# Cross attention in a decoder layer: a new order of the score matmuls, the half transposes and the copies out of PSUM

## The chip, the cores and the metric

The kernel runs on one core of one Trainium2 chip. The metric is device microseconds for one execution of the whole program; lower is better. All data are float32; matmuls that need speed take operands as float32r, which are split by hand into a high and a low part so that the product keeps its accuracy.

## The reference

One decoder layer on two sequences of 256 tokens with 128 features: causal self attention, cross attention over 512 context tokens, and a gated block with grouped attention and eight experts, each followed by a layer norm. The change lies in the cross attention:

```python
xn = layer_norm(context); ln = layer_norm(x)          # 2 x 512 x 128, 2 x 256 x 128
q = ln @ Wq                                           # 16 heads of 64
k, v = split(concatenate([xn, ln], axis=1) @ Wkv)     # 768 keys per sequence
w = softmax(einsum('bhqd,bhkd->bhqk', q, k) / 8)      # 256 x 768 per head
out = einsum('bhqk,bhkd->bhqd', w, v) @ Wout
```

## The kernel before

**Steps.** The cross attention runs as 32 steps (`STEPS`): step s stands for one sequence b, one pair of heads c and one block of 128 queries i. Steps 0 to 15 are the first sequence, 16 to 31 the second. In each step the two heads of the pair (hh or u = 0 and 1) are worked on. The features of head 0 lie on partitions 0 to 63, those of head 1 on partitions 64 to 127, so a score matmul of head 0 uses rows 0 to 63 of the TensorE array alone and one of head 1 rows 64 to 127.

**TensorE** (`x_step`, called once per step). A phase per head: six score matmuls (`x_score`, L845 for 512 context keys and L847 for 256 own keys; high by high, low by high, high by low) into PSUM banks 0 and 1 (head 0) or 2 and 3 (head 1), and twelve half transposes (L858 in `x_turn`) of the normalized probabilities of the step two earlier. In phase 0 these are `x_upper`: they read queries 64 to 127, that is the row group that head 0's scores leave free. In phase 1 they are `x_lower`, on queries 0 to 63. The twelve go by key tiles of both heads: n = 0 to 5 belong to head 0 of that earlier step, 6 to 11 to head 1. In the kernel before, `TURNS` strews them behind the six scores of the phase (3, 1, 3, 1, 3, 1). After both phases `x_values(s - 3)` (L964) multiplies the probabilities of the step three earlier with V, 24 matmuls that use all 128 rows of the array.

**PSUM banks of the transposes.** Upper halves n = 0 to 7 go to bank 6, lower ones n = 0 to 7 to bank 4, and n = 8 to 11 of both to bank 5. Semaphore `s_tr` rises three times per step: when bank 6 is full, when bank 4 is full, when bank 5 is full. The banks are copied to `probsT` by ScalarE (L1420, one per step) and VectorE (L1882, two per step); `x_upper` and `x_lower` wait for the copies of the step before (`s_cpA`, `s_cpD`).

**The loop through the other engines.** VectorE takes the row maximum of each head's scores (`x_max`, L1873), ScalarE the exponential with the row sum (`x_exp`, L1410), VectorE the reciprocal of both sums (`x_recip`, L1888), and GpSimd (POOL) multiplies the probabilities (`x_norm`, L330, one per head). The scores of head hh in step s wait for the exponential of head hh in step s - 1 (`s_ex`), which frees their PSUM banks. Of the exponentials, that of head 0 waits for lower half transpose n = 5 of the step two earlier, that of head 1 for all of them, since they share a buffer of four slots.

**Side work in the loop.** In even steps up to 16 ScalarE rounds one pair of query heads of the second sequence (`q_high`, L1449) and GpSimd takes the rest (`q_low`, L336). Step 19 carries the output projection of the first sequence (`x_output`, L998), and steps 20 to 30 some work of the next block on VectorE and ScalarE; `SLOT` puts two transposes (L782) into step 24 and four matmuls (L790) into step 26, each at the end of phase 0.

**Order per iteration before.** ScalarE: exponential of head 0, copy of bank 5, exponential of head 1, `q_high`, `x_out`. VectorE: reciprocal of step s - 1, maximum of head 0, copy of bank 6, maximum of head 1, copy of bank 4, side work. Every engine takes its instructions in the order written.

Of the kernel before, what the change touches and what calls it, by code (L numbers as in the profile page):

```python
# [16 lines left out]
ACT = mybir.ActivationFunctionType  # L17
# [11 lines left out]
NP = XH // 2  # L29
# [16 lines left out]
def decoder_layer(nc, d_a, d_x, d_ctx, d_cols, d_wkv, d_wq, d_wout, d_g, d_we1, d_we2, d_be, d_out):  # L46
    ctx = ExitStack()
    with ctx:
# [44 lines left out]
        pT = at("probsT", 2 * 12 * P, F, o_sc + 12 * KB)  # L93
# [17 lines left out]
        def bank(n, a=0, b=512):  # L111
            return ps[:, n, a:b]
# [5 lines left out]
        def attn_buffers(tag, o_qst, o_kst, o_vp, o_pt, o_ots, o_otok, o_ott, o_qs, o_ks, o_h, kgroups):  # L118
# [88 lines left out]
        s_S, s_mx, s_ex, s_tr, s_cpA, s_cpD, s_pv, s_oev = (sem(n) for n in (  # L207
            "x_scores", "x_max", "x_exp", "x_transposed", "x_copied_act", "x_copied_dve", "x_pv", "x_o_evacuated"))
# [12 lines left out]
        NS = len(STEPS)  # L221
# [423 lines left out]
        def _(pe):  # L645
# [214 lines left out]
            def x_upper(s, n):  # L860

                if n == 0:
                    pe.wait_ge(s_n0, s + 1)
                    if s > 0:
                        pe.wait_ge(s_cpD, 2 * (s - 1) + 1)
                    else:
                        pe.wait_ge(s_q1a, 1)
                if n == KT:
                    pe.wait_ge(s_n1, s + 1)
                if n == 8 and s > 0:  # L870
                    pe.wait_ge(s_cpA, s)
                if n == 8 and s == 0:
                    pe.wait_ge(s_q1d, 1)
                ins = x_turn(s, 1, n)
                if n == 7:
                    ins.then_inc(s_tr, 1)
                if n == 11:
                    ins.then_inc(s_shared, 1)

            def x_lower(s, n):  # L880

                if n == 0 and s > 0:
                    pe.wait_ge(s_cpD, 2 * (s - 1) + 2)
                if n == 0 and s == 0:
                    pe.wait_ge(s_q1a, 2)
                if n == 8:
                    pe.wait_ge(s_shared, s + 1)
                ins = x_turn(s, 0, n)
                if n == KT - 1:
                    ins.then_inc(s_half, 1)  # L890
                if n in (7, 11):
                    ins.then_inc(s_tr, 1)

            TURNS = (0, 3, 4, 7, 8, 11, 12)

            def x_step(s, turn):

                b, c, i = STEPS[s]
                if s == 0:
                    pe.wait_ge(s_lhi, lat_hi(12))  # L900
                    pe.wait_ge(s_llo, lat_lo(12))
                if b == 1 and i == 0:
                    pe.wait_ge(s_q1l, c + 1)
                for hh in range(2):
                    if s > 0:
                        pe.wait_ge(s_ex, 2 * s - 1 + hh)
                    for m in range(6):
                        last = x_score(s, hh, m)
                        if m == 5:
                            last.then_inc(s_S, 1)  # L910
                        if turn is not None:
                            for n in range(TURNS[m], TURNS[m + 1]):
                                if hh == 0:
                                    x_upper(turn, n)
                                else:
                                    x_lower(turn, n)
                    if hh == 0:
                        x_slot(s)

# [325 lines left out]
        def _(act):  # L1245
            A = nc.scalar
# [151 lines left out]
            def x_exp(s, heads=(0, 1)):  # L1398
                for u in heads:
                    b, c, i = STEPS[s]  # L1400
                    k = x_col(s, u)
                    slot = (2 * s + u) % 4
                    act.wait_ge(s_mx, 2 * s + u + 1)
                    if s <= 1:
                        act.wait_ge(s_lch, (16, 20, 24, 24)[2 * s + u])
                    if s >= 2 and u == 0:
                        act.wait_ge(s_half, s - 1)
                    if s >= 2 and u == 1:
                        act.wait_ge(s_tr, 3 * (s - 1))
                    A.activation(pr[:, slot * 768:slot * 768 + 768],  # L1410
                                 ps[:, 2 * u:2 * u + 2, :].rearrange("p a b -> p (a b)")[:, 0:768],
                                 ACT.Exp, bias=negmax[:, (2 * s + u) % 8:(2 * s + u) % 8 + 1],
                                 accum_out=psums[:, k:k + 1]).then_inc(s_ex, 1)

            def x_copy(s):
                act.wait_ge(s_tr, 3 * s + 3)
                if s >= 2:
                    act.wait_ge(s_pv, s - 1)
                p0 = (s % 2) * 1536 + 1024
                A.activation(pT[:, p0:p0 + 512], bank(5), ACT.Copy).then_inc(s_cpA, 1)  # L1420

            def x_norm_last(s):

# [19 lines left out]
            def q_high(c):  # L1443

                w = slice(S * c, S * c + S)
                act.wait_ge(s_q1a, 2)
                act.wait_ge(s_q1d, 2)
                act.wait_ge(s_S, 4 * c + 4)
                A.activation(qh[:, w], ot[:, w], ACT.Copy).then_inc(s_q1h, 1)  # L1449
# [126 lines left out]
            x_exp(0, (1,))  # L1576
            for s in range(1, NS):
                x_slot(s)
                x_exp(s, (0,))
                if s > 1:  # L1580
                    x_copy(s - 2)
                x_exp(s, (1,))
                if s == 1:
                    q_keep(0)
                    q_keep(2)
                if s % 2 == 0 and s <= 2 * NP:
                    q_high(s // 2 - 1)
                if s > 2:
                    x_out(s - 3)
                if s == 20:  # L1590
                    ln_rstd(4, 0, 2)
                if s == 25:
                    f_rms(0)
                if s == 27:
                    f_head_squares(0)
                if s == 28:
                    f_head_rms(0)
                if s == 29:
                    f_hi(0)
# [63 lines left out]
        def _(dve):  # L1663
# [204 lines left out]
            def x_max(s, u):  # L1868
                dve.wait_ge(s_S, 2 * s + u + 1)
                if s >= 4:  # L1870
                    dve.wait_ge(s_ex, 2 * (s - 4) + u + 1)
                k = (2 * s + u) % 8
                V.tensor_reduce(negmax[:, k:k + 1], ps[:, 2 * u:2 * u + 2, :].rearrange("p a b -> p (a b)")[:, 0:768],  # L1873
                                X, ALU.max, negate=True).then_inc(s_mx, 1)

            def x_copy(s, bk):

                dve.wait_ge(s_tr, 3 * s + (1 if bk == 6 else 2))
                if s >= 2:
                    dve.wait_ge(s_pv, s - 1)  # L1880
                p0 = (s % 2) * 1536 + (512 if bk == 6 else 0)
                V.tensor_copy(pT[:, p0:p0 + 512], bank(bk)).then_inc(s_cpD, 1)  # L1882

            def x_recip(s):

                dve.wait_ge(s_ex, 2 * s + 2)
                k = x_col(s, 0)
                V.reciprocal(rc[:, k:k + 2], psums[:, k:k + 2]).then_inc(s_rc, 1)  # L1888
# [20 lines left out]
            def x_slot(s):  # L1909
                what = SLOT.get(s, ("",))  # L1910
                if what[0] == "qkv":
                    f_h(0, 7)
# [15 lines left out]
            hh = a2.h[:, :].rearrange("p (t n d) -> p t n d", t=NT, d=HD)  # L1928
# [164 lines left out]
            for n in range(7, len(LCH) - 4):  # L2093
                lat_low(n)
            for s in range(NS):
                if s > 0:
                    x_recip(s - 1)
                x_max(s, 0)
                x_slot(s)
                if s > 1:  # L2100
                    x_copy(s - 2, 6)
                x_max(s, 1)
                if s == 0:
                    for n in range(len(LCH) - 4, len(LCH)):
                        lat_low(n)
                if s == 1:
                    q_keep(1)
                    q_keep(3)
                if s > 1:
                    x_copy(s - 2, 4)  # L2110
                if s == 19:
                    x_add(0, 7)
                if s == 20:
                    dve.wait_ge(s_xadd, 1)
                    ln_stats(4, xs, 0, 2)
                if s == 21:
                    ln_apply(4, xs, xs, s_xn, 0, 2)
                if s == 27:
                    f_rope(0)
                if s == 28:  # L2120
                    f_squares(0)
                if s == 29:
                    f_scale(0)
                if s == 30:
                    f_low(0)
            x_recip(NS - 1)
            x_norm_last(NS - 1)
            x_copy(NS - 2, 6)
            x_copy(NS - 2, 4)
            x_copy(NS - 1, 6)  # L2130
            x_copy(NS - 1, 4)
            x_add(1, 7)
            dve.wait_ge(s_xadd, 2)
# [19 lines left out]
            n = f_gated(0)  # L2153
# [103 lines left out]
```

## Time and profile before

| | before |
|---|---|
| median of 3 runs | 367.96 us (366.96 to 368.66) |
| the profiled execution | 365.6 us |
| its span, first to last instruction | 363.8 us |
| TensorE busy | 315.2 us (87%) |
| VectorE busy | 244.5 us (67%) |
| ScalarE busy | 191.1 us (53%) |
| GpSimd busy | 152.9 us (42%) |

The span is that of the profiled execution; 1.8 us lie around it. Busy time is the union of an engine's instructions. In a timeline each row tells when an instruction (or a merged run of like instructions) began, how long it took, and, in brackets, how long the engine had been idle before it and who ended that. TensorE's matmuls are pipelined: the starts tell the pace, and the durations overlap. The granted TensorE clock is 1.00 of full speed in the whole stretch of the cross attention.

### The profile page before, as it was taken

What the parts mean: (1) busy time and instruction counts of PE and PEld (TensorE: products, weight loads), DVE (VectorE), ACT (ScalarE), POOL (GpSimd) and SP (SyncE); (2) the same over time, 40 slices, a digit from 0 to 9 for tenths busy, and PEclk for the clock granted to TensorE, in tenths of its full rate; (3) what the DMA queues carried; (4) which work ended last, traced back from release to release, by engine and by line L of the source; (5) the groups of instructions that cost most, each with busy time, mean ns of one, the idle gap of its engine ahead of it and who ended that gap; (6) DMA issues with size and microseconds to landing.
All of it is one profiled execution on the core that took longest, in us unless ns stands there. A gap on an engine that the chain in (4) does not pass through costs nothing.

```text
span 363.8 us, 7674 instructions
## 1 busy us (share of the span) xinstructions
PE 315.2 (87%) x3072; PEld 242.8 (67%) x3072; DVE 244.5 (67%) x446; ACT 191.1 (53%) x424; POOL 152.9 (42%) x142
## 2 busy tenths in 40 slices
PE   4688999998998999999999999997868788988882
PEld 2456767676776778787788888785546556665661
DVE  1996534479767777777749789937628645666746
ACT  1441577657666666776637678743270372154230
POOL 4461000000037888777857777729555004304300
PEclk9976999999999999999999999999899898999998
DMA  7300000000000000006300000000000000000000
GB/s 270 134 0 2 0 3 0 3 2 0 0 0 2 2 3 5 2 2 273 139 3 3 2 2 2 2 3 3 2 0 2 0 2 0 0 0 2 1 14 14
DMA packets 1922, 8.15 MB, mean 22 GB/s; under 512 B 344, under 2 KB 600, under 8 KB 1632
## 3 DMA queue, kind: packets, MB, share of 16 engines
q1 hardware_dynamic: 1456, 6.88, 4.9%
q10 hardware_dynamic: 432, 0.79, 0.7%
q8 instruction: 24, 0.39, 0.4%
q14 instruction: 10, 0.08, 0.1%
HBM read 7.41 MB, written 0.26 MB: 21 GB/s over the span
## 4 chain that ended last, share of the span: by engine, by line
PE 51%; DVE 16%; ACT 11%; POOL 10%; issue 8%; DMA 2%; POOLq 1%; SPq 0%; DVEq 0%; ACTq 0%
POOL probs L330 7%; PE ps L964 5%; PE ps L858 5%; PE ps L845 4%; PE ps L648 4%; DVE stats L606 3%; DVE negmax L1873 3%; ACT ga_pt L584 3%; PE ps L650 3%; PE ps L551 3%; PE ps L649 3%; DMA wkv_raw<-d_wkv 2%; PE ps L1109 2%; PE ps L998 2%; PE ps L847 2%
## 5 line engine op out<-in xcount | busy, mean ns | idle before, releaser
L330 POOL TENSOR_TENSOR probs<-probs,rc 128x768 f32<-128x768 f32 x62 | 89.5, 1471 | 95.9 <-DVE rc L1888 95.8
L1410 ACT ACTIVATE probs<-ps,negmax 128x768 f32<-128x768 f32 x64 | 57.7, 902 | 38.1 <-DVE negmax L1873 36.9
L1873 DVE TENSOR_REDUCE negmax<-ps 128x1 f32<-128x768 f32 x64 | 60.9, 952 | 13.7 <-PE ps L847 13.3
L858 PE MATMUL ps<-ident,probs 64*128 64x64 f32 x768 | 61.0, 226 | 4.4 <-POOL probs L330 3.4
L858 PEld LDWEIGHTS ps<-ident,probs 64*128 64x128 f32 x768 | 52.9, 138 | 8.2 <-POOL probs L330 6.6
L1882 DVE COPY probsT<-ps 128x512 f32<-128x512 f32 x64 | 43.4, 682 | 1.0 <-PE ps L858 1.0
L964 PE MATMUL ps<-probsT,vc 128*64 128x128 f32 x512 | 35.0, 279 | 1.2 <-DVE xs L1900 0.6
L606 DVE TENSOR_REDUCE stats<-ps 128x4 f32<-128x1024 f32 (+1 forms) x24 | 28.2, 1218 | 9.5 <-PE ps L450 7.3
L384 POOL TENSOR_TENSOR xm_lo<-mask_rows,h2T_lo 128x512 fp32r<-128x512 f32 x8 | 14.0, 1755 | 47.7 <-ACT mask_rows L1555 47.7
L964 PEld LDWEIGHTS ps<-probsT,vc 128*64 128x64 f32 x512 | 27.4, 136 | 8.4 <-issue 8.0
L845 PE MATMUL ps<-kc_hi,q_hi 64*128 64x512 f32 x64 | 31.5, 492 | 1.4 <-ACT probs L1410 1.3
L845 PE MATMUL ps<-kc_hi,q_lo 64*128 64x512 f32 x64 | 25.2, 394 | 0.0
L845 PE MATMUL ps<-kc_lo,q_hi 64*128 64x512 f32 x64 | 25.2, 394 | 0.0
L1420 ACT ACTIVATE probsT<-ps 128x512 f32<-128x512 f32 x32 | 18.8, 589 | 1.4 <-PE ps L858 1.4
L964 PE MATMUL ps<-probsT,vl 128*64 128x128 f32 x256 | 19.5, 273 | 0.0
L845 PEld LDWEIGHTS ps<-kc_hi,q_hi 64*128 64x128 f32 x64 | 11.8, 185 | 10.8 <-issue 5.7
L847 PE MATMUL ps<-kl_lo,q_hi 64*128 64x256 f32 x64 | 18.8, 294 | 0.0
L847 PE MATMUL ps<-kl_hi,q_hi 64*128 64x256 f32 x64 | 17.9, 280 | 0.0
L1769 DVE TENSOR_TENSOR kc_lo<-ps,kc_hi 128x512 fp32r<-128x512 f32 x16 | 10.7, 686 | 10.4 <-ACT kc_hi L1323 10.4
L847 PE MATMUL ps<-kl_hi,q_lo 64*128 64x256 f32 x64 | 17.7, 276 | 0.0
L1109 PE MATMUL ps<-w_hi,xm_hi 128*128 128x512 f32 x32 | 14.3, 446 | 3.8 <-POOL xm_lo L384 3.0
L1311 ACT ACTIVATE vc<-ps 128x512 f32<-128x512 f32 x16 | 9.6, 598 | 12.9 <-PE ps L650 12.1
(273 smaller groups left out, 758.6 us busy)
## 6 DMA issues: line engine op xcount, KB each, us to landing
w_raw<-d_we SPq DMA_DIRECT2D x1, 2048.0 KB, 9.1
w_raw<-d_we SPq DMA_DIRECT2D x1, 1024.0 KB, 11.0
wA<-d_a SPq DMA_DIRECT2D x1, 768.0 KB, 4.5
wG<-d_g SPq DMA_DIRECT2D x1, 556.0 KB, 11.9
ctx_tok<-d_ctx SPq DMA_DIRECT2D x1, 512.0 KB, 7.2
wkv_raw<-d_wkv ACTq DMA_DIRECT2D x1, 512.0 KB, 7.7
wkv_raw<-d_wkv SPq DMA_DIRECT2D x1, 512.0 KB, 8.9
xq_w<-d_wq SPq DMA_DIRECT2D x1, 512.0 KB, 9.7
```

Source lines behind the costliest of these rows:

```text
L330: pool.tensor_tensor(p, p, rc[:, k:k + 1].to_broadcast([P, KT * P]), ALU.mult).then_inc(s_done, 1)
L606: dve.tensor_reduce(dst, src, X, ALU.max, negate=True).then_inc(a.s_max, 1)
L648: pe.matmul(out, xh, wh, start=start, stop=False)
L845: return pe.matmul(bank(2 * hh), qq, kk, start=(m < 2), stop=(m > 3))
L847: return pe.matmul(bank(2 * hh + 1, 0, S), qq, kk, start=(m < 2), stop=(m > 3))
L858: return pe.transpose(out, pr[rows, (slot * KT + kt) * P:(slot * KT + kt + 1) * P], ident[rows, rows])
L964: last = pe.matmul(ps[64 * hh:64 * hh + 64, 7, 0:P].rearrange("p (h c) -> p h c", h=2), v, p, start=(kt == 0), stop=(kt == KT - 1))
L1109: pe.matmul(bank(t), xmh[b][:, xx], w1h[:, ww], start=(e == 0), stop=False)
L1410: A.activation(pr[:, slot * 768:slot * 768 + 768], ps[:, 2 * u:2 * u + 2, :].rearrange("p a b -> p (a b)")[:, 0:768], ACT.Exp, bias=negmax ...
L1420: A.activation(pT[:, p0:p0 + 512], bank(5), ACT.Copy).then_inc(s_cpA, 1)
L1873: V.tensor_reduce(negmax[:, k:k + 1], ps[:, 2 * u:2 * u + 2, :].rearrange("p a b -> p (a b)")[:, 0:768], X, ALU.max, negate=True).then_inc ...
L1882: V.tensor_copy(pT[:, p0:p0 + 512], bank(bk)).then_inc(s_cpD, 1)
```

## The change

Three things are reordered; no instruction is added or dropped.

1. TensorE: in each phase the six scores stand ahead of the twelve half transposes. `TURNS` goes.
2. The copy of bank 6 (upper halves, full first) moves from VectorE to ScalarE, and that of bank 5 (full last) from ScalarE to VectorE. ScalarE takes its copy ahead of both exponentials, and `q_high` ahead of the copy. VectorE takes both maxima first, then the copies of banks 5 and 4.
3. The reciprocal of step s stands at the end of iteration s, ahead of the side work, where it stood at the head of iteration s + 1.

```diff
@@ x_upper
                     if s > 0:
-                        pe.wait_ge(s_cpD, 2 * (s - 1) + 1)
+                        pe.wait_ge(s_cpA, s)
...
                 if n == 8 and s > 0:
-                    pe.wait_ge(s_cpA, s)
+                    pe.wait_ge(s_cpD, 2 * (s - 1) + 1)
@@ x_step
-            TURNS = (0, 3, 4, 7, 8, 11, 12)
...
                         last = x_score(s, hh, m)
                         if m == 5:
                             last.then_inc(s_S, 1)
-                        if turn is not None:
-                            for n in range(TURNS[m], TURNS[m + 1]):
-                                if hh == 0:
-                                    x_upper(turn, n)
-                                else:
-                                    x_lower(turn, n)
+                    if turn is not None:
+                        for n in range(12):
+                            if hh == 0:
+                                x_upper(turn, n)
+                            else:
+                                x_lower(turn, n)
@@ ScalarE, x_copy
-                act.wait_ge(s_tr, 3 * s + 3)
+                act.wait_ge(s_tr, 3 * s + 1)
...
-                p0 = (s % 2) * 1536 + 1024
-                A.activation(pT[:, p0:p0 + 512], bank(5), ACT.Copy).then_inc(s_cpA, 1)
+                p0 = (s % 2) * 1536 + 512
+                A.activation(pT[:, p0:p0 + 512], bank(6), ACT.Copy).then_inc(s_cpA, 1)
@@ ScalarE, iteration s
-                x_exp(s, (0,))
+                if s % 2 == 0 and s <= 2 * NP:
+                    q_high(s // 2 - 1)
                 if s > 1:
                     x_copy(s - 2)
-                x_exp(s, (1,))
+                x_exp(s)
...
-                if s % 2 == 0 and s <= 2 * NP:
-                    q_high(s // 2 - 1)
@@ VectorE, iteration s
-                if s > 0:
-                    x_recip(s - 1)
                 x_max(s, 0)
                 x_slot(s)
+                x_max(s, 1)
                 if s > 1:
-                    x_copy(s - 2, 6)
-                x_max(s, 1)
+                    x_copy(s - 2, 5)
...
                 if s > 1:
                     x_copy(s - 2, 4)
+                x_recip(s)
```

After the loop, where the last two steps are transposed by `x_last_turns` (24 half transposes of both row groups in turn), VectorE copies banks 5 and 4 in place of 6 and 4.

## Rows read from the trace of the kernel before

**Rows 1.** The chain that ended last, two steps of it (start, us, what).
```profile
151.35 0.27 PE ps L858
...
152.12 0.97 DVE negmax L1873
...
155.57 0.31 ACT q_hi L1449
...
155.95 0.74 POOL q_lo L336
156.69 2.86 POOL probs L330 x2
159.59 0.27 PE ps L858
```
**Rows 2.** TensorE's timeline (start, us, engine, line, operation): phases of one step.
```profile
154.44 0.50 PE L845 MATMUL ps<-kc_hi,q_hi 64*128 64x512 f32 x1
...
155.62 0.49 PE L845 MATMUL ps<-kc_hi,q_hi 64*128 64x512 f32 x1
...
156.86 1.09 PE L964 MATMUL ps<-probsT,vc 128*64 128x128 f32 x16
...
158.32 0.50 PE L845 MATMUL ps<-kc_hi,q_hi 64*128 64x512 f32 x1
```
**Rows 3.** TensorE's timeline: value matmuls of steps 0, 15, 16 and 28.
```profile
115.62 1.09 PE L964 MATMUL ps<-probsT,vc 128*64 128x128 f32 x16
...
177.70 1.09 PE L964 MATMUL ps<-probsT,vc 128*64 128x128 f32 x16
...
186.07 1.09 PE L964 MATMUL ps<-probsT,vc 128*64 128x128 f32 x16 [0.61 <-DVE xs L1900]
...
233.52 1.09 PE L964 MATMUL ps<-probsT,vc 128*64 128x128 f32 x16
```
**Rows 4.** TensorE's timeline: step 0, scores of both heads, no transposes.
```profile
99.00 0.50 PE L845 MATMUL ps<-kc_hi,q_hi 64*128 64x512 f32 x1
...
99.46 0.39 PE L845 MATMUL ps<-kc_lo,q_hi 64*128 64x512 f32 x1
99.47 0.50 PE L845 MATMUL ps<-kc_hi,q_hi 64*128 64x512 f32 x1
99.69 0.27 PE L847 MATMUL ps<-kl_lo,q_hi 64*128 64x256 f32 x1
...
100.04 0.28 PE L847 MATMUL ps<-kl_hi,q_lo 64*128 64x256 f32 x1
```
**Rows 5.** TensorE's timeline: phase 0 of step 20, first and last transpose, next score.
```profile
187.54 0.52 PE L858 MATMUL ps<-ident,probs 64*128 64x64 f32 x5
...
188.27 0.22 PE L858 MATMUL ps<-ident,probs 64*128 64x64 f32 x1
188.30 0.48 PE L845 MATMUL ps<-kc_hi,q_hi 64*128 64x512 f32 x1
```
**Rows 6.** TensorE's timeline: the 24 half transposes of step 30, then value matmuls.
```profile
235.94 0.96 PE L858 MATMUL ps<-ident,probs 64*128 64x64 f32 x24 [0.89 <-DVE probsT L1882]
236.82 1.09 PE L964 MATMUL ps<-probsT,vc 128*64 128x128 f32 x16
```
**Rows 7.** TensorE's timeline: what the slots of steps 24 and 26 add.
```profile
203.92 0.44 PE L782 MATMUL ps<-ident,xs 128*128 128x128 f32 x2
...
212.03 0.92 PE L790 MATMUL ps<-wG,x2T 128*128 128x192 f32 x4 [0.19 <-ACT ot L1435]
```
**Rows 8.** VectorE's timeline: the maxima of step 0, and a maximum and a reciprocal.
```profile
100.35 1.82 DVE L1873 TENSOR_REDUCE negmax<-ps 128x1 f32<-128x768 f32 x2 [0.37 <-PE ps L847]
...
153.60 0.95 DVE L1873 TENSOR_REDUCE negmax<-ps 128x1 f32<-128x768 f32 x1
...
155.60 0.17 DVE L1888 RECIPROCAL rc<-stats 128x2 f32<-128x2 f32 x1 [0.46 <-ACT probs L1410]
```
**Rows 9.** ScalarE's timeline: exponential of head 1 in the same iteration.
```profile
154.58 0.90 ACT L1410 ACTIVATE probs<-ps,negmax 128x768 f32<-128x768 f32 x1
```

More of the change, by code:

```diff
@@ L1876, in x_copy @@
             def x_copy(s, bk):
-                dve.wait_ge(s_tr, 3 * s + (1 if bk == 6 else 2))
+                dve.wait_ge(s_tr, 3 * s + (3 if bk == 5 else 2))
                 if s >= 2:
                     dve.wait_ge(s_pv, s - 1)
-                p0 = (s % 2) * 1536 + (512 if bk == 6 else 0)
+                p0 = (s % 2) * 1536 + (1024 if bk == 5 else 0)
                 V.tensor_copy(pT[:, p0:p0 + 512], bank(bk)).then_inc(s_cpD, 1)
@@ L2125, in _ @@
                     f_low(0)
-            x_recip(NS - 1)
             x_norm_last(NS - 1)
-            x_copy(NS - 2, 6)
+            x_copy(NS - 2, 5)
             x_copy(NS - 2, 4)
-            x_copy(NS - 1, 6)
+            x_copy(NS - 1, 5)
             x_copy(NS - 1, 4)
```

## Prediction

> **What bounds the kernel now.** I read the chain that ended last first, then TensorE's timeline of the same stretch, then those of VectorE and ScalarE. In the first sequence (steps 2 to 15) the chain runs around a loop of four engines: a half transpose, a maximum on VectorE, ScalarE's exponentials and `q_high`, `q_low` and two normalizations on GpSimd, and the next half transpose 8.24 us later, two steps on [rows 1]. The loop closes on TensorE because the transposes are strewn between the scores: one that waits for GpSimd holds the scores behind it. Only every second step has that wait; in the other, phase 0 takes 155.62 - 154.44 = 1.18 us, phase 1 takes 1.24, and the value matmuls 1.46 up to the next score, 3.88 in all [rows 2]. The mean step from the value matmuls of step 0 to those of step 15 is (177.70 - 115.62) / 15 = 4.14 us; from those of step 16 to those of step 28 it is 47.45 / 12 = 3.95 us [rows 3], with `q_low` gone and side work on VectorE and in two slots instead. So TensorE is close behind the loop everywhere, and the change must be judged by two numbers: what the loop gives back, and what the new order costs TensorE itself.
>
> **What the old order hides on TensorE.** The six scores of a head, alone, start over 100.04 - 99.00 = 1.04 us [rows 4]. Twelve half transposes start over 188.27 - 187.54 = 0.73 us, and they did that among six scores, as the first score of head 1 came at 188.30, only 0.03 us after the last of them [rows 5]. So today the transposes cost nothing: scores and transposes use different rows of the array and run side by side. What remains is 0.77 us for an unhindered phase 0, and a step of 3.5 us if nothing else waits.
>
> **The new order on TensorE.** The question is when the first transpose may start when six scores of the other row group stand ahead of it. The nearest rows are step 0, where head 1's first score stands behind exactly six scores of head 0, with no semaphore between. It started at 99.47, together with the third score of head 0 (99.46) and ahead of the fourth (99.69) and sixth (100.04) [rows 4]. So an instruction for the other row group passes three scores that have not started, but not four or five. I take that 0.47 us.
>
> The Trainium skill ("TensorE: Matmul & The Clock Gate", Part 3: Packing small matmuls — row/col tiling, what overlaps and what doesn't) states that matmuls start and end strictly in program order and that only weight loads are pulled ahead. By that rule the transposes would wait for the start of the sixth score; the start times of step 0 speak against it, and it is a rival below.
>
> Phase 0: 0.47 to the first transpose, 0.73 to the last, 0.03 to the first score of head 1, which needs the transposes' row group: 1.23 us. Phase 1: 0.47 + 0.73, and then from the last transpose to the value matmuls, which need all rows. In step 30 the 24 transposes start over 0.96 less the 0.22 of one, 0.74 us, so the last starts at 236.68 and the values at 236.82: 0.14 [rows 5, 6]. Phase 1 is 1.34 us, longer than the 1.24 of today [rows 2]. With 1.46 for the values the step is 1.23 + 1.34 + 1.46 = **4.03 us**, and TensorE is its bound.
>
> **Does another engine bind at 4.03?** I count from the first score of a step. Scores end for VectorE 0.31 us after the sixth starts (100.35 against 100.04) [rows 4, 8], so the maximum of head 0 starts at 1.36 and its exponential at 2.35. The latter lasts 1.04 until it frees the banks, as from 154.58 to the score at 155.62 [rows 2, 9]: 3.39, where the next step's score needs it at 4.03. Head 1: sixth score at 2.27, maximum at 2.58, exponential at 3.57, free at 4.61, needed at 4.03 + 1.23 = 5.26. The reciprocal comes 2.00 us after the maximum of head 1 started [rows 8], at 4.58, and GpSimd's two normalizations take 2.86 us [rows 1]: ready at about 7.5, needed at 2 x 4.03 + 0.47 = 8.5. So each loop has 0.6 to 1.0 us of slack. `q_low` (0.74) [rows 1] fits into GpSimd's slack: 2 x 2.86 + 0.74 = 6.5 of 8.06 us. Moving `q_high` ahead costs nothing, as ScalarE is free from about 4.9 to 6.4 and its inputs are old; if that cover were gone, its 0.3 us would lie on the exponentials. ScalarE's copy of bank 6 stands ahead of both exponentials and so makes them wait for GpSimd's normalizations; the transposes that fill bank 6 end at about 1.2, the copy at about 1.8, ahead of 2.35. Price nothing now, and up to what GpSimd is late if the 1.0 us of slack goes. The earlier reciprocal takes it out from behind the side work, which nobody waits for; that side work now delays the next maximum as before, within the 0.6 us.
>
> **The sum.** Steps to the values of step 15: 15 x (4.03 - 4.14) = -1.6 us. Steps to the values of step 28: 12 x (4.03 - 3.95) = +0.9; the two slots are inside the old 47.45 but not in my 4.03, and use all rows behind phase 0: +0.44 and +0.92 [rows 7], with 0.1 each for the drain ahead: +1.6. Side work on VectorE beyond its slack: between 0 and 1 us, I take 0.2. Beginning, step 19 and the last turns: the copy of bank 6 in the last turns starts some 0.2 us sooner, and the phases of step 19 ahead of the output projection are longer by as much: 0. Net **+1.1 us**, on the profiled execution 365.6 + 1.1 = 366.7. That execution is 2.4 us below the median of the runs, 367.96, so the forecast for the median is 367.96 + 1.1 = **369.0 us**: the loop is cut, and TensorE takes its place, for nothing.
>
> Bounds of the term that decides: a phase could lose or gain 0.04 us (drain and pace), so the step is 3.95 to 4.11 and the sum over 27 steps +1.1 with 2.2 either way. Own range of this case, with the spread of the medians: 366 to 372 us. A change under 0.5% (1.84 us) is about what a measurement of this kernel can't tell from none.
>
> **Rivals.**
> - *Transposes pass later.* If a transpose, unlike a score, may only start with the fourth or fifth score (0.70 us after the first), each phase grows by 0.23, the step is 4.49 and the sum 1.1 + 27 x 0.46 + about 1 at the ends = +14.5: 382 us. For it: no row shows a transpose passing three scores. Against: the score did.
> - *Transposes in strict order* (slower, the other side of my forecast). The first transpose starts with the sixth score, 1.04 us after the first. Each phase grows by 0.57, the step is 5.17, and 27 x 1.14 + 1.1 + about 3 in steps 2, 3, 19 and the tail gives +35: 403 us. It decides as soon as the pass of step 0 does not exist for transposes. Against it: rows 4. It is the case that the page's rule of program order would give.
> - *Transposes pass at once.* If the sequencer runs far enough ahead that the transposes start with the first score as now, phase 0 stays at 0.77. Then the loop through VectorE binds: maximum of head 1 at 2.24, exponential after that of head 0 at 3.33, free at 4.4, which gives a step of about 3.6. First stretch 15 x (3.6 - 4.14) = -8, second 12 x (3.6 - 3.95) + 1.6 = -2.6: 357 to 358 us. Against it: head 1's first score in step 0 waited 0.47 us although nothing but those six scores stood ahead.
> - *GpSimd's loop is not cut*, since ScalarE's exponentials now stand behind the copy of bank 6: it would need the normalizations 1.0 us later than worked out; then the step returns to 4.1 to 4.3 and the time to 370 to 373. I count it as the upper part of the first case.
>
> **Chances.** The first case 0.72 (within it faster by over 0.5% 0.04, within 0.5% 0.45, slower 0.23), later pass 0.09, strict order 0.06, pass at once 0.13. Faster 0.04 + 0.13 = 0.17, same 0.45, slower 0.23 + 0.15 = 0.38. The range leaves out the two slow rivals (0.15) and the far end of the fast one: 360 to 373 us.
>
> **What would show it.** In the new trace's timeline of TensorE the first transpose of a phase starts 0.47 us after the first score, beside the third; phase 0 is 1.23, phase 1 1.34, the value matmuls of neighbouring steps 4.03 apart in both sequences with no alternation of even and odd steps. No transpose waits for GpSimd, and the chain of waits names almost only TensorE between 112 and 234 us. VectorE should be idle ahead of its maxima, for TensorE. If the transposes start at 0.70 or 1.04, or at 0, a rival holds; if a wait for GpSimd remains ahead of them, the last one does.

## The result, and the profile after

The changed kernel takes 374.5 us (372.9 to 375.5, four runs) against 368.0 us; the ratio is 1.0186, 95% interval 1.0152 to 1.022. The forecast was 369.0 us, in a range of 360 to 373: the change costs 6.5 us where 1.1 were forecast, and the result lies above the range. The profiled execution took 375.3 us with a span of 373.5, 9.7 us more than the span before. By the timeline 6.7 of these arise up to the end of the cross attention (its last value matmuls begin at 248.16, before at 241.46); the other 3.0 us lie behind it, where not an instruction is changed. In the profiled executions of this document that unchanged part takes 121.2 to 125.1 us (from the start of the last eight value matmuls, 249.06 here, to the end), so these 3.0 us are not put down to the change.

The page's first and fourth part, whole lines of the changed kernel, and below them the fourth part's line of the kernel before:

```profile
PE 325.5 (87%) x3072; PEld 261.3 (70%) x3072; DVE 251.9 (67%) x446; ACT 191.0 (51%) x424; POOL 153.7 (41%) x142
...
PE 68%; DVE 15%; ACT 7%; issue 5%; DMA 2%; POOL 1%; POOLq 0%; SPq 0%; DVEq 0%; ACTq 0%
```

```profile
PE 51%; DVE 16%; ACT 11%; POOL 10%; issue 8%; DMA 2%; POOLq 1%; SPq 0%; DVEq 0%; ACTq 0%
```

GpSimd's share of the chain (the work that ended last, followed back) was 10% before and is 1%: the loop is cut. TensorE has 68% in place of 51%. VectorE's busy time rose by 7.4 us (from 244.5), though it has the same 446 instructions. That is the odd line of the page.

TensorE's timeline in step 13 (start, us, engine, line, operation); it answers to [rows 2]:

```profile
165.81 0.50 PE L845 MATMUL ps<-kc_hi,q_hi 64*128 64x512 f32 x1
...
166.27 0.39 PE L845 MATMUL ps<-kc_lo,q_hi 64*128 64x512 f32 x1
166.28 0.40 PE L858 MATMUL ps<-ident,probs 64*128 64x64 f32 x3
166.50 0.27 PE L847 MATMUL ps<-kl_lo,q_hi 64*128 64x256 f32 x1
...
167.04 0.47 PE L845 MATMUL ps<-kc_hi,q_hi 64*128 64x512 f32 x1
...
168.37 1.09 PE L962 MATMUL ps<-probsT,vc 128*64 128x128 f32 x16
...
169.83 0.50 PE L845 MATMUL ps<-kc_hi,q_hi 64*128 64x512 f32 x1
```

The first transpose starts 0.47 us after the first score, beside the third one and ahead of the fourth. Phase 0 takes 1.23 us, phase 1 1.33, the values 1.46: 4.02 us.

The value matmuls of steps 0, 15, 16 and 28, as in [rows 3]:

```profile
116.13 1.09 PE L962 MATMUL ps<-probsT,vc 128*64 128x128 f32 x16
...
176.40 1.09 PE L962 MATMUL ps<-probsT,vc 128*64 128x128 f32 x16
...
184.87 1.09 PE L962 MATMUL ps<-probsT,vc 128*64 128x128 f32 x16 [0.61 <-DVE xs L1898]
...
239.13 1.09 PE L962 MATMUL ps<-probsT,vc 128*64 128x128 f32 x16
```

The first stretch takes 60.27 us (forecast 60.45, before 62.08), that is 4.02 us a step. The second takes 54.26 us, where 49.9 were forecast and the kernel before needs 47.45. The loss is there, and TensorE's idle times say where in it:

```profile
226.42 0.49 PE L845 MATMUL ps<-kc_hi,q_hi 64*128 64x512 f32 x1 [2.03 <-ACT probs L1408]
...
236.58 0.50 PE L845 MATMUL ps<-kc_hi,q_hi 64*128 64x512 f32 x1 [0.62 <-ACT probs L1408]
...
242.62 0.96 PE L858 MATMUL ps<-ident,probs 64*128 64x64 f32 x24 [1.95 <-DVE probsT L1880]
```

These waits follow the side work of steps 27, 29 and 30: it delays VectorE's next maximum, and with it the exponential that frees the PSUM banks. VectorE's timeline ahead of the longest wait, changed kernel:

```profile
220.91 0.15 DVE L1886 RECIPROCAL rc<-stats 128x2 f32<-128x2 f32 x1
220.99 1.81 DVE L1935 TENSOR_TENSOR rope_out<-ga_h,wG 128x160 f32<-128x160 f32 x2
222.84 1.64 DVE L1940 TENSOR_TENSOR rope_out<-rope_out,rope_tmp 128x320 f32<-128x320 f32 x1
224.40 0.95 DVE L1871 TENSOR_REDUCE negmax<-ps 128x1 f32<-128x768 f32 x1
```

and GpSimd's:

```profile
221.15 2.98 POOL L330 TENSOR_TENSOR probs<-probs,rc 128x768 f32<-128x768 f32 x2 [1.10 <-DVE rc L1886]
```

The same instructions in the kernel before, VectorE:

```profile
219.89 0.55 DVE L1937 TENSOR_TENSOR rope_out<-ga_h,wG 128x160 f32<-128x160 f32 x2
220.47 0.49 DVE L1942 TENSOR_TENSOR rope_out<-rope_out,rope_tmp 128x320 f32<-128x320 f32 x1
220.88 0.16 DVE L1888 RECIPROCAL rc<-stats 128x2 f32<-128x2 f32 x1
```

Two multiplications and an addition take 1.07 us before the change (219.89 to 220.96) and 3.49 us after it (220.99 to 224.48). Before, the reciprocal stood behind them, so GpSimd was idle while they ran. In the changed kernel the reciprocal stands ahead of them and releases GpSimd's two normalizations (221.15 to 224.13) just as they begin; the last addition ends 0.35 us after GpSimd does, and its undisturbed duration is 0.49. VectorE and GpSimd seem to take turns by whole instructions. The Trainium skill ("SBUF — State Buffer", SBUF: two separate sides) says so: VectorE and GpSimd share a pair of SBUF ports as an exclusive lock, held for a whole instruction, and a VectorE instruction needs it in a mode with two ports or, against a GpSimd instruction that reads SBUF, with two SBUF inputs. The trace agrees: the addition of two SBUF tensors takes 1.64 us beside the normalizations, which read SBUF, and 0.49 alone. The prediction did not weigh this rule.

### The profile page after: what moved, and what is told of

Same layout as the page of the kernel before. It is cut to its first block, busy times and chain, and to the rows that moved or that the text cites. A ratio compares the mean times of both kernels' runs of the same rounds, so it can differ in the third digit from the quotient of the medians.

```text
span 373.5 us, 7674 instructions
## 1 busy us (share of the span) xinstructions
PE 325.5 (87%) x3072; PEld 261.3 (70%) x3072; DVE 251.9 (67%) x446; ACT 191.0 (51%) x424; POOL 153.7 (41%) x142
## 4 chain that ended last, share of the span: by engine, by line
PE 68%; DVE 15%; ACT 7%; issue 5%; DMA 2%; POOL 1%; POOLq 0%; SPq 0%; DVEq 0%; ACTq 0%
PE ps L962 10%; PE ps L845 8%; PE ps L858 7%; PE ps L847 4%; PE ps L648 3%; PE ps L551 3%; PE ps L1153 3%; PE ps L650 3%; PE ps L649 3%; DVE stats L606 3%; ACT ga_pt L584 3%; DMA wkv_raw<-d_wkv 2%; PE ps L1107 2%; PE ps L403 2%; PE ps L996 2%
## 5 line engine op out<-in xcount | busy, mean ns | idle before, releaser
L858 PE MATMUL ps<-ident,probs 64*128 64x64 f32 x768 | 60.0, 228 | 2.1 <-DVE probsT L1880 2.0
L858 PEld LDWEIGHTS ps<-ident,probs 64*128 64x128 f32 x768 | 51.5, 140 | 2.5 <-issue 2.5
L1880 DVE COPY probsT<-ps 128x512 f32<-128x512 f32 x64 | 40.9, 681 | 1.8 <-PE ps L858 1.8
L847 PE MATMUL ps<-kl_lo,q_hi 64*128 64x256 f32 x64 | 17.9, 280 | 0.0
## 6 DMA issues: line engine op xcount, KB each, us to landing
w_raw<-d_we SPq DMA_DIRECT2D x1, 1024.0 KB, 10.5
```

Source lines behind the costliest of these rows:

```text
L847: return pe.matmul(bank(2 * hh + 1, 0, S), qq, kk, start=(m < 2), stop=(m > 3))
L858: return pe.transpose(out, pr[rows, (slot * KT + kt) * P:(slot * KT + kt + 1) * P], ident[rows, rows])
```

## The experiments

The cause is tested by two theories. Theory A: the loss beyond the forecast comes from the moved reciprocal, through that contention. Theory B: the later transposes alone make the kernel that slow, and the long side work is a symptom. All ratios are to the kernel before, run on the same chip.

| kernel | us | ratio | 95% interval |
|---|---|---|---|
| changed | 374.5 | 1.0186 | 1.0152 to 1.022 |
| e1, reciprocal behind the side work | 369.3 | 1.0058 | 1.0029 to 1.0087 |
| e2, only the reciprocal early | 377.9 | 1.0304 | 1.0268 to 1.0339 |
| e3, only scores first | 370.7 | 1.0104 | 1.006 to 1.0148 |
| e4, strewn, new copies and `q_high` | 355.5 | 0.9701 | 0.9665 to 0.9737 |
| e5, four scores ahead | 356.2 | 0.9698 | 0.9652 to 0.9743 |
| e5b, five scores ahead | 362.9 | 0.9889 | 0.9858 to 0.9919 |
| e7, only `q_high` early | 362.1 | 0.9866 | 0.9819 to 0.9913 |
| e8, only the copies | 361.7 | 0.9861 | 0.9808 to 0.9914 |

**e1: the reciprocal back behind the side work.**

```diff
 (changed kernel, VectorE, iteration s)
                     x_copy(s - 2, 4)
-                x_recip(s)
                 if s == 19:
...
                 if s == 30:
                     f_low(0)
+                x_recip(s)
```

> The changed kernel with one line moved: the reciprocal of step s again stands behind the side work of iteration s on VectorE. Theory A (VectorE's side work and GpSimd's normalizations hold each other up at SBUF, since the early reciprocal starts the normalizations just as the side work begins): the addition at L1940, 1.64 us in the changed kernel and 0.49 in the kernel before, falls back to 0.5, the stalls of 2.03 and 0.62 us ahead of the scores of steps 30 and 31 go, and the time falls by 4.5 to 6 us from 374.5, to 368.5 to 370, that is 0.1% to 0.5% above the kernel before. Theory B (the later transposes alone make the new kernel slower and the long side work is a symptom): 373 to 375 us, 1.3% to 1.9% above.

It measured 369.3 us, ratio 1.0058. VectorE's timeline at the same place, e1:

```profile
221.03 0.55 DVE L1935 TENSOR_TENSOR rope_out<-ga_h,wG 128x160 f32<-128x160 f32 x2
221.62 0.49 DVE L1940 TENSOR_TENSOR rope_out<-rope_out,rope_tmp 128x320 f32<-128x320 f32 x1
```

All side work is back at its old durations, and TensorE is busy without a gap: the value matmuls of step 16 start at 185.33 and those of step 28 at 235.02, 49.69 us, where the recorded sum had 49.9. One line moved gives back 1.0186 - 1.0058 = 1.3% or 4.7 us. Theory B falls: the transposes are as late in e1 as in the changed kernel.

**e2: the reciprocal alone.**

```diff
 (kernel before, VectorE, iteration s)
-                if s > 0:
-                    x_recip(s - 1)
                 x_max(s, 0)
...
                     x_copy(s - 2, 4)
+                x_recip(s)
                 if s == 19:
...
-            x_recip(NS - 1)
```

> The kernel before with the third part of the change alone: the reciprocal of step s stands at the end of iteration s, ahead of the side work. TensorE's order and the copies are the old ones. Theory A: the side work of steps 21, 27, 29 and 30 lengthens to the 1.2 to 1.8 us of the changed kernel and the time rises by 3 to 5 us, to 371 to 373. Theory B: no change or a gain, 366.5 to 368.5.

377.9 us: the sign and the side work are those of theory A, the size is 10.9 us and not 3 to 5. VectorE's and TensorE's timelines of e2:

```profile
223.74 0.17 DVE L1888 RECIPROCAL rc<-stats 128x2 f32<-128x2 f32 x1 [0.46 <-ACT probs L1410]
223.82 1.81 DVE L1937 TENSOR_TENSOR rope_out<-ga_h,wG 128x160 f32<-128x160 f32 x2
225.67 1.64 DVE L1942 TENSOR_TENSOR rope_out<-rope_out,rope_tmp 128x320 f32<-128x320 f32 x1
```

```profile
229.25 0.52 PE L845 MATMUL ps<-kc_hi,q_hi 64*128 64x512 f32 x1 [2.71 <-ACT probs L1410]
```

I had priced e2 by the changed kernel, where each step has slack on VectorE (0.58 us idle ahead of a maximum). Two further costs show in e2's rows. With the old order of copies the reciprocal has to wait 0.46 us for ScalarE's exponential. In the kernel before, the side work fills that time; in e2 VectorE idles through it ahead of the side work (223.74). The changed kernel has no such wait (220.91), as there the copies stand between. And behind the wait of 2.71 us the granted TensorE clock is at half from about 230.3 to 237.1: from the score at 229.25 to the values of step 27 at 238.38 pass 9.13 us, where the kernel before needs 6.42 (223.17 to 229.59). So e2 prices more than the contention, and its 10.9 us are not split by a run. All of it falls on steps with side work: the 15 steps of the first sequence, which have none on VectorE, take 62.09 us (before 62.08).

In e2 the stretch from the values of step 16 to those of step 28 is 7.7 us longer than before (187.58 to 242.70), and from there to the last values another 2.9.

**e3: scores first alone.** The edit is the `x_step` part of the diff, in the kernel before.

> The kernel before with the first part of the change alone: six scores ahead of the twelve transposes in each phase; copies and reciprocal as before. Theory A: the step between value matmuls is 4.02 us as in the changed kernel, the side work keeps its old durations, and the time is that of the recorded sum, 368.5 to 370. Theory B: 373 to 375, as the changed kernel. If the old order of copies matters with it (ScalarE's copy of bank 5 between the exponentials waits for the last transpose of phase 1), the step is up to 0.1 us longer and the time up to 372.

370.7 us, ratio 1.0104; the side work has its old durations. The steps are not all 4.02 us: in the first sequence they alternate between 4.02 and 4.22, and 15 of them take 62.07 us, as in the kernel before. So scores first does not cut the loop of the first sequence; it gives a pair of steps of 8.24 us as before [rows 1]. In the longer step whose scores start at 134.93 the transposes of head 1 still come behind GpSimd: its pair of normalizations ends at 135.91, and five transposes start at 136.08. What cuts the loop is elsewhere in the change. The first sequence is 1.8 us longer than in the changed kernel, and the time lies above the 368.5 to 370 of theory A; the branch in which the old order of copies matters, up to 372, is the nearer one.

**e4: strewn transposes, with the rest of e1.**

```diff
 (e1, x_step: as in the kernel before)
+            TURNS = (0, 3, 4, 7, 8, 11, 12)
...
+                            for n in range(TURNS[m], TURNS[m + 1]):
```

> The first run of this set with the transposes strewn between the scores again (3, 1, 3, 1, 3, 1): of the change only the new order of copies and of q_high is left. If the step of 4.02 us is TensorE's own price for scores first and the loop of the kernel before is cut by the copies and q_high alone, the step falls to 3.6 to 3.7 and the time to 358 to 361 us. If scores first is what cuts the loop (a transpose that waits for GpSimd holds scores back), the step stays at 4.0 to 4.15 in the first sequence and the time is 364 to 368.

355.5 us, 3.0% below the kernel before and 2.5 us below the lower end of the faster branch expected. The values of step 0 and of step 15, TensorE's timeline of e4:

```profile
117.81 1.09 PE L964 MATMUL ps<-probsT,vc 128*64 128x128 f32 x16
...
170.75 1.09 PE L964 MATMUL ps<-probsT,vc 128*64 128x128 f32 x16
```

That is 52.94 / 15 = 3.53 us a step, the 3.5 us that the prediction named as an unhindered step. e4 differs from e1 only in the order on TensorE, so scores first costs 1.0058 - 0.9701 = 3.6%, 13 us, once the loop is out of the way (10.5 us by the two profiled executions, from the values of step 0 to those of step 31).

**e5 and e5b: how many scores may stand ahead.**

```diff
-            TURNS = (0, 3, 4, 7, 8, 11, 12)
+            TURNS = (0, 0, 0, 0, 8, 11, 12)      # e5: four scores ahead
+            TURNS = (0, 0, 0, 0, 0, 11, 12)      # e5b: five
```

> The fourth run (strewn transposes, new copies, reciprocal behind the side work) with four scores ahead of the first eight transposes of a phase, then one score, three transposes, one score, one transpose. Theory P (an instruction for the other row group passes up to three scores that have not started): behind four scores the first transpose may start when the second score's weights are loaded, about 0.11 us after the first score, phase 0 lasts 0.11 + 0.73 + 0.03 = 0.87 us, phase 1 stays at the scores' own 1.24, the step is 3.57 us and the time 355 to 358 us. If transposes are held by the sum of all instructions ahead, whatever their row group, the first one would start at 0.34 or later and the step is 3.8 us or more, 362 us or more.

> As the run before it, with five scores ahead of eleven transposes, then the sixth score and the last transpose. Theory P: the first transpose starts with the second score, 0.34 us after the first; phase 0 is 0.34 + 0.73 + 0.03 = 1.10, phase 1 1.24, the step 3.80 us; over 27 steps that is 0.27 us each above the strewn order, so 362 to 364 us. If the pass has no fixed depth, the time is that of four or of six scores ahead: 356 or 369.

e5 takes 356.2 us, e5b 362.9. The start of one phase 0 in each, TensorE's timeline, e5 first:

```profile
142.54 0.50 PE L845 MATMUL ps<-kc_hi,q_hi 64*128 64x512 f32 x1
142.55 0.52 PE L858 MATMUL ps<-ident,probs 64*128 64x64 f32 x5
```

```profile
149.94 0.49 PE L845 MATMUL ps<-kc_hi,q_hi 64*128 64x512 f32 x1
150.28 0.27 PE L847 MATMUL ps<-kl_hi,q_hi 64*128 64x256 f32 x1
150.29 0.27 PE L858 MATMUL ps<-ident,probs 64*128 64x64 f32 x1
```

Behind four scores the first transpose starts after 0.01 us, with the first score and sooner than the 0.11 expected; behind five it starts after 0.35, with the second score, and behind six after 0.47, with the third. The step of e5b is 3.80 us throughout, as expected; that of e5 is 3.53 on the mean, as in e4, and not the 3.57 expected. In all three the transposes start once three scores are left that have not started: up to three are passed, and a fourth holds them back. Four scores ahead are free, each further one is paid.

**e7 and e8: which part cuts the loop.**

```diff
 (e7: kernel before, ScalarE, iteration s)
+                if s % 2 == 0 and s <= 2 * NP:
+                    q_high(s // 2 - 1)
                 x_exp(s, (0,))
...
-                if s % 2 == 0 and s <= 2 * NP:
-                    q_high(s // 2 - 1)
```

e8 is e4 with these two lines back behind the exponentials.

> The kernel before with q_high alone moved ahead of the exponentials on ScalarE. The loop of two steps (8.24 us in the kernel before) loses q_high and q_low behind the second exponential, 0.31 + 0.74 us, and becomes about 7.4: the mean step of the first sequence falls from 4.14 to 3.7 to 3.8 us and the time by 5 to 6.5 us, to 360.5 to 362. If the copy between the exponentials carries the loop instead, the time stays within 1 us of the kernel before.

> The fourth run with q_high back behind the exponentials: of the change only the copies (bank 6 on ScalarE ahead of both exponentials, banks 5 and 4 on VectorE behind both maxima) are left. The loop of two steps loses the copy between the exponentials, 0.57 us, and keeps q_high and q_low: 8.24 - 0.57 = 7.67, a step of 3.84 in the first sequence, and a second sequence at TensorE's floor as in the fourth run (2 to 4 us gained there): 359 to 362 us. If q_high alone made the fourth run's gain in the first sequence, the step there stays at 4.1 and the time is 364 us.

e7 takes 362.1 us and e8 361.7, each 1.3% to 1.4% below the kernel before. The 15 steps of the first sequence take 56.48 us in e7 (3.77 each) and 58.49 in e8 (3.90 each). In e8 every second step still waits for GpSimd:

```profile
148.68 0.27 PE L858 MATMUL ps<-ident,probs 64*128 64x64 f32 x1 [0.27 <-POOL probs L330]
```

Each part takes its own piece out of the loop of two steps; together (e4) they bring it under TensorE's own time, and no wait for GpSimd is left in the first sequence.

**e6: the contention by itself.**

```diff
 (e1, VectorE, iteration s)
+                if 6 <= s < 10:                                   # ahead of the reciprocal
+                    for _ in range(3):
+                        ...
+                        probe = v(V.tensor_copy(lnT[:, P:2 * P], lnT[:, 0:P]))
...
                 x_recip(s)
+                if 10 <= s < 14:                                  # the same, behind it
```

> A probe of the disputed cost in a stretch without side work. Base is the first run (reciprocal behind the side work). Added on VectorE: three chained copies of 128x128 float32 from SBUF to SBUF per iteration, in steps 6 to 9 ahead of the reciprocal, when GpSimd is idle or nearly so, and in steps 10 to 13 behind it, when the two normalizations have just been released. Theory A: ahead of the reciprocal each copy takes 0.15 to 0.25 us; behind it, the first may still slip in ahead of GpSimd, and at least one of each three takes 1.2 to 1.6 us, ending with GpSimd's first normalization, so the three together take some 1.6 us. If the side work was slow for its form or its data, all copies take the same 0.15 to 0.25 us. VectorE's copies out of PSUM (L1880) keep their 0.68 us in all steps, also beside a normalization.

One execution of 375.2 us (the kernel before took 368.45 on the same chip); the evidence is in its rows, not in its time. The two groups of twelve copies, by their lines (minimum, median and maximum in ns):

```profile
L2112 DVE COPY lnT<-lnT x12: 217/227/528, 130.9 to 143.4; 128x128 f32<-128x128 f32 x12
```

```profile
L2133 DVE COPY lnT<-lnT x12: 198/1392/1473, 147.0 to 167.1; 128x128 f32<-128x128 f32 x12
```

The same copy takes 0.23 us ahead of the reciprocal and up to 1.47 us behind it. (One of the first twelve took 0.53 us; it lay beside GpSimd's `q_low`.) Three of them beside the normalizations, VectorE and then GpSimd:

```profile
153.25 3.13 DVE L2133 COPY lnT<-lnT 128x128 f32<-128x128 f32 x3
```

```profile
153.40 2.90 POOL L330 TENSOR_TENSOR probs<-probs,rc 128x768 f32<-128x768 f32 x2 [3.16 <-DVE rc L1886]
```

The first slips in, the second waits for one normalization and the third for the other: the three end at 156.38, GpSimd at 156.30. I expected one wait of three, 1.6 us; there are two, 3.1 to 3.4 us. VectorE's copies out of PSUM (L1880) take 0.68 us on the mean in this stretch, also beside a normalization. Where the copies stand behind the reciprocal, TensorE waits for the exponentials they hold up:

```profile
164.38 0.49 PE L845 MATMUL ps<-kc_hi,q_hi 64*128 64x512 f32 x1 [1.96 <-ACT probs L1408]
```

## Why the prediction was wrong, step by step

**What bounds the kernel.** Right that the first sequence ran in a loop through GpSimd, and that the change cuts it. The reason given was wrong: "The loop closes on TensorE because the transposes are strewn between the scores". Scores first alone leaves the pair of steps at 8.24 us (e3), and with the transposes strewn the copies and `q_high` cut it, each by a piece (e7, e8, both in e4). As the change holds all of these parts, the error did not show in the number.

**TensorE's new step.** Right, to the size: first transpose at 0.47 us, phases of 1.23 and 1.33, a step of 4.02 us where 4.03 stood, and no alternation in the changed kernel. The bound from step 0 [rows 4] holds for transposes too, and e5 and e5b give the same depth behind four and five scores. The rivals "pass later", "strict order" and "pass at once" all fall, the rule of program order with them: in the changed kernel the first transpose starts at 166.28, ahead of the fourth score at 166.50. So on TensorE the order of starts is not the order written, where the rows differ. The rival in which GpSimd's loop stays falls as well.

**The first sequence.** Forecast -1.6 us, measured 60.27 - 62.08 = -1.8.

**The second sequence.** Forecast +2.5 us without side work (+0.9 and +1.6). With the contention removed (e1) the stretch is 49.69 us, +2.2. Right.

**The step that failed** is that of the moved reciprocal: "The earlier reciprocal takes it out from behind the side work, which nobody waits for; that side work now delays the next maximum as before, within the 0.6 us", and in the sum "Side work on VectorE beyond its slack: between 0 and 1 us, I take 0.2". The sum took it that an instruction moved beside another engine's keeps its duration. Moving the reciprocal moved GpSimd's two normalizations as well, from behind VectorE's side work to beside it, and the three instructions of 1.07 us took 3.49. In the changed kernel the same stretch is 54.26 - 49.69 = 4.6 us longer than in e1, and from the values of step 28 to those of step 29 4.38 us pass against 3.32, 1.1 more. That makes 5.6 us by the two profiled executions, 1.1 of them through the lower clock behind the longest wait (last section). By the medians the term is 1.0186 - 1.0058 = 1.3%, 4.7 us, where 0.2 stood and 1 was the bound. The rest of the miss is e1's own 0.58% (2.1 us) against the forecast 1.1. The interval of e1, 0.29% to 0.87%, holds the forecast, and in the profiled execution of e1 the stretch from the first score to the last value matmuls is 0.75 us longer than before (to their last eight; 99.79 to 243.89 against 99.00 to 242.35). So this last 1 us is not shown to lie in the changed stretch, and stays open.

**The slack of 0.6 us a step** was about right (VectorE is 0.58 us idle ahead of a maximum in the changed kernel) and hid the loss: with the side work at its old durations TensorE never waits for it between steps 16 and 31, as e1 shows, but 2.4 us more in one step are past it.

**Net.** The sign of the likeliest case was right and the size off by a factor of six, because one part of the change was taken as nearly free.

## What to carry to other kernels

When an instruction is moved that releases another engine, list what that engine will then do and beside what. VectorE's float32 copies, products and sums from SBUF to SBUF took turns with GpSimd's products by whole instructions, so place them where GpSimd waits (here ahead of the reciprocal), and let copies out of PSUM stand beside GpSimd. Half-array matmuls for different rows hide each other as long as no more than four of one half stand ahead of the other half's; batch them further and each extra one is paid in full. When a change has several parts, price each part: here two parts gained 3.0% together, scores first then cost 3.6% and the early reciprocal 1.3%, and the fastest kernels (e4, 355.5 us, and e5 within its interval) do without the reciprocal's move and without six scores ahead. A part's price depends on the rest: on the kernel before, scores first alone cost 1.0% (e3) and the early reciprocal alone 3.0% (e2).

## What the runs showed of the hardware that I had not expected

- A VectorE copy of 128x128 float32 from SBUF to SBUF takes 0.23 us undisturbed and up to 1.47 us beside GpSimd's multiplication (1.47 us itself); three chained copies wait for two of its instructions. GpSimd is held up too, by less: its pair of normalizations takes 2.98 us (at 221.15) to 3.31 us (at 232.44) in the changed kernel in place of 2.89. Not all of VectorE's work from SBUF is held: two batch norm statistics (L1681) take 0.49 us from 191.05 beside a normalization that started at 191.21, and 0.48 us in the kernel before.
- After a wait of about 2 us in the midst of the cross attention the granted TensorE clock fell to half, from 2.4 to 1.2 GHz, about 1 us after TensorE had taken up work again. The changed kernel in stretches (start and end, then busy time and instructions of PE, PEld, DVE, ACT and POOL, the granted clock, the DMA share and GB/s):

```profile
222.00:227.40 5.40, 3.37 (x55) 3.02 (x55) 5.37 (x8) 2.89 (x7) 2.12 (x2) 1.00 0.01 3
227.40:230.80 3.40, 3.40 (x35) 3.18 (x34) 3.16 (x6) 1.60 (x5) 2.89 (x2) 0.50 0.00 0
230.80:235.00 4.20, 4.20 (x66) 3.87 (x66) 4.17 (x7) 2.06 (x8) 2.56 (x2) 1.00 0.00 0
```

  From the first score after the wait to the values took 3.67 us there (226.42 to 230.09) in place of 2.56, so the wait of 2.03 us cost another 1.1. It happened in e2 (wait of 2.71 us, half clock from about 230.3) and in e6 (1.88 us, from about 153.4) too, but not behind e6's later waits of 1.96 and 1.98 us. Why those were spared stays open.
- In e2 the move of one instruction of 0.17 us cost 10.9 us, 3.0% of the kernel, through the three things named there.
